# Two expert stages written out instead of looped, and expert numbers read one word at a time

## The edit

VectorE's part becomes one straight line of 113 chunks, and so does ScalarE's; their waits on semaphores compare with constants instead of registers, and their buffers are addressed by constants. The words of expert numbers are read singly: one for the chunks 0 to 5, one for 6 to 11, one for 12 to 15 of each group of 16, one chunk ahead of use. ScalarE reads a word before `hidden` of the chunk ahead of it, TensorE between `up` and `down`.

```diff
-        def expert_words(g, count, engine):
-
-            _, words = nc.values_load_multi_w_load_instructions(
-                packed[0:1, DS(g * WG, -(-count // PER))], engines=[engine], min_val=0, max_val=X ** PER - 1,
...
-            return words
-
-        def expert(words, u, engine):
-            return engine.snap(engine.to_reg((words[u // PER] >> 4 * (u % PER)) & (X - 1)), min_val=0, max_val=X - 1)
+        def expert_word(j, engine):
+
+            at = j // CU * WG + j % CU // PER
+            return nc.values_load_multi_w_load_instructions(
+                packed[0:1, at:at + 1], engines=[engine], min_val=0, max_val=X ** PER - 1,
...
+        def opens(j):
+            return j < NCH and j % CU % PER == 0
+
+        def expert(word, j, engine):
+            return engine.snap(engine.to_reg((word >> 4 * (j % CU % PER)) & (X - 1)), min_val=0, max_val=X - 1)
...
-            for j in range(LR):
-                rows_T(j + 2, j % 2)
-                hidden_low(j + 1, (j + 1) % 2)
-                result(j, j, 0, j // 2 if j >= 2 else None)
-            with dve.Fori(1, (NCH - 2) // LR) as g:
-                for u in range(LR):
-                    rows_T(g * LR + u + 2, u % 2)
-                    hidden_low(g * LR + u + 1, (u + 1) % 2)
-                    result(g * LR + u, u, g, g * (LR // 2) + u // 2)
-            for j in range((NCH - 2) // LR * LR, NCH):
+            for j in range(NCH):
                 if j + 2 < NCH:
                     rows_T(j + 2, j % 2)
                 if j + 1 < NCH:
                     hidden_low(j + 1, (j + 1) % 2)
-                result(j, j % LR, j // LR, j // 2)
+                result(j, j % LR, j // LR, j // 2 if j >= 2 else None)
...
-            with act.Fori(0, NCH // CU) as g:
-                words = expert_words(g, CU, mybir.EngineType.Activation)
-                for u in range(CU):
-                    hidden(g * CU + u, u, expert(words, u, nc.scalar))
-            hidden(NCH - 1, 0, expert(expert_words(NCH // CU, 1, mybir.EngineType.Activation), 0, nc.scalar))
+            word = expert_word(0, mybir.EngineType.Activation)
+            for j in range(NCH):
+                e = expert(word, j, nc.scalar)
+                if opens(j + 1):
+                    word = expert_word(j + 1, mybir.EngineType.Activation)
+                hidden(j, e)
...
+            word = expert_word(0, mybir.EngineType.PE)
             for j in range(-1, NCH):
-                if (j + 1) % CU == 0 and j + 1 < NCH:
-                    words = expert_words((j + 1) // CU, min(CU, NCH - j - 1), mybir.EngineType.PE)
                 if j >= 0 and j + 2 < NCH:
                     chunk_T(j + 2)
                 if j + 1 < NCH:
-                    following = expert(words, (j + 1) % CU, nc.tensor)
+                    following = expert(word, j + 1, nc.tensor)
                     up(j + 1, (j + 1) % 2, following)
+                if opens(j + 2):
+                    word = expert_word(j + 2, mybir.EngineType.PE)
                 if j >= 0:
                     down(j, j % 2, this)
                 this = following
```

More of the change, by code:

```diff
@@ L287, in prog @@
         block = ctx.enter_context(nc.Block())
-        def expert_words(g, count, engine):
-            _, words = nc.values_load_multi_w_load_instructions(
-                packed[0:1, DS(g * WG, -(-count // PER))], engines=[engine], min_val=0, max_val=X ** PER - 1,
-                skip_runtime_bounds_check_because="each word is a sum of six numbers below 16 times powers of 16, made on the chip")
-            return words
-        def expert(words, u, engine):
-            return engine.snap(engine.to_reg((words[u // PER] >> 4 * (u % PER)) & (X - 1)), min_val=0, max_val=X - 1)
+        def expert_word(j, engine):
+            at = j // CU * WG + j % CU // PER
+            return nc.values_load_multi_w_load_instructions(
+                packed[0:1, at:at + 1], engines=[engine], min_val=0, max_val=X ** PER - 1,
+                skip_runtime_bounds_check_because="each word is a sum of six numbers below 16 times powers of 16, made on the chip")[1][0]
+        def opens(j):
+            return j < NCH and j % CU % PER == 0
+        def expert(word, j, engine):
+            return engine.snap(engine.to_reg((word >> 4 * (j % CU % PER)) & (X - 1)), min_val=0, max_val=X - 1)
         def apart(engine):
@@ L1150, in _, with hidden @@
                     A.activation(split(e, m, 0), piece(e, m), ACT.Copy, scale=up2[:, m:m + 1]).then_inc(s_whi, 1)
-            def hidden(j, u, e):
+            def hidden(j, e):
                 act.wait_ge(s_eo, j + 1)
-                act.dma_start(wb2[:, u % LR, :], eb2[DS(e, 1), :].to_broadcast([128, F])).then_inc(s_wb[u % LR], 16)
+                act.dma_start(wb2[:, j % LR, :], eb2[DS(e, 1), :].to_broadcast([128, F])).then_inc(s_wb[j % LR], 16)
                 act.wait_ge(s_ffn, j + 1)
@@ L1161, in hidden @@
                     for a in range(2 * m, 2 * m + 2):
-                        A.activation(hs[:, u % 2, a * 128:(a + 1) * 128], ps[:, 2 + 4 * (u % 2) + m, (a % 2) * 128:(a % 2 + 1) * 128],
+                        A.activation(hs[:, j % 2, a * 128:(a + 1) * 128], ps[:, 2 + 4 * (j % 2) + m, (a % 2) * 128:(a % 2 + 1) * 128],
                                      ACT.Relu, bias=b1T[:, DS(e * HA + a, 1)], scale=back[:, 0:1]).then_inc(s_hs, 1)
@@ L1165, in hidden @@
                     act.wait_ge(s_hs, 4 * j + 2 * m + 2)
-                    A.activation(hT[:, u % 2, 0, part], hs[:, u % 2, part], ACT.Copy).then_inc(s_hh, 1)
-            with act.Fori(0, NCH // CU) as g:
-                words = expert_words(g, CU, mybir.EngineType.Activation)
-                for u in range(CU):
-                    hidden(g * CU + u, u, expert(words, u, nc.scalar))
-            hidden(NCH - 1, 0, expert(expert_words(NCH // CU, 1, mybir.EngineType.Activation), 0, nc.scalar))
+                    A.activation(hT[:, j % 2, 0, part], hs[:, j % 2, part], ACT.Copy).then_inc(s_hh, 1)
+            word = expert_word(0, mybir.EngineType.Activation)
[4 more added lines that the diff above has]
+                hidden(j, e)
             with act.Fori(0, NT // GR) as g:
```

## The computation

```python
gate_logits = x @ gate_w + gate_b                       # x: 6250 x 256
topk_vals, topk_idx = jax.lax.top_k(gate_logits, 2)     # 16 experts, 2 of them for each row
topk_w = jax.nn.softmax(topk_vals, axis=-1)
h = relu(einsum('bsh,ehf->bsef', x, w1) + b1)           # 256 -> 512
expert_out = einsum('bsef,efh->bseh', h, w2) + b2       # 512 -> 256
moe = sum(topk_w[..., None] * take_along_axis(expert_out, topk_idx))
```

## Baseline

| what | us |
|---|---|
| median of 3 runs (1618.55 to 1625.24) | 1624.7 |
| the profiled execution's own time | 1623.71 |
| its span in the trace | 1622.0 |
| TensorE busy, whole span | 1225.6 |
| VectorE busy, whole span | 1215.3 |
| ScalarE busy, whole span | 969.4 |
| GpSimd busy, whole span | 577.6 |

### One profiled run, no edit

How to read it: one execution, slowest core, us unless ns; L and a number is a source line. 1 busy time by engine, 2 the same in 40 slices (tenths; PEclk the granted TensorE clock), 3 DMA queues, 4 the chain that set the end, 5 groups by cost and what they waited for, 6 DMA issues and landing times.

```text
span 1622.0 us, 34486 instructions
## 1 busy us (share of the span) xinstructions
PE 1225.6 (76%) x9827; PEld 808.3 (50%) x9827; DVE 1215.3 (75%) x2052; ACT 969.4 (60%) x1989; POOL 577.6 (36%) x561
## 2 busy tenths in 40 slices
PE   3058229999999999999999976124999999999000
PEld 2045115555555555555555576123777777777000
DVE  8999977777777777777776445997677677777598
ACT  6646866666666666666666660176676667667122
POOL 2000036444444444443442026011565555554210
PEclk8579659999999999999999955576999999999555
DMA  8012441110011111111111016275443434443895
GB/s 228 0 44 81 122 146 47 40 39 28 29 40 40 38 40 40 31 35 40 40 38 32 0 61 216 89 257 173 121 122 115 117 117 121 116 116 112 279 335 183
DMA packets 112056, 156.88 MB, mean 97 GB/s; under 512 B 11780, under 2 KB 92187, under 8 KB 111844
## 3 DMA queue, kind: packets, MB, share of 16 engines
q1 hardware_dynamic: 78410, 93.81, 18.1%
q0 software_dynamic: 15936, 45.91, 9.0%
q10 hardware_dynamic: 17602, 15.87, 4.4%
HBM read 114.07 MB, written 41.46 MB: 96 GB/s over the span
## 4 chain that ended last, share of the span: by engine, by line
PE 66%; DVE 21%; DMA 5%; issue 3%; ACT 3%; SPq 1%; DVEq 0%; ACTq 0%; POOL 0%; POOLq 0%
PE ps L1270 34%; PE ps L1359 9%; PE ps L1260 9%; PE ps L1371 8%; DVE keys L644 4%; DVE keys L643 4%; PE ps L1307 2%; PE ps L1300 2%; DMA arena<-xb_d 1%; PE ps L1349 1%; DVE stats L619 1%; ACT arena L1150 1%; ACT arena L1162 1%; DVE arena L670 1%; DVE arena L976 1%
## 5 line engine op out<-in xcount | busy, mean ns | idle before, releaser
L1270 PE MATMUL ps<-arena 128*128 128x512 f16 x2548 | 654.7, 380 | 0.0
L1105 ACT ACTIVATE arena<-ps 128x512 f16<-128x512 f32 x637 | 378.8, 596 | 235.1 <-PE ps L1260 233.0
L720 DVE TENSOR_TENSOR arena<-kp,arena 128x1664 f16<-128x1664 f16 x196 | 224.6, 1146 | 121.4 <-PE ps L1260 65.5
L1270 PEld LDWEIGHTS ps<-arena 128*128 128x128 f16 x2548 | 222.8, 98 | 151.6 <-issue 1.3
L1260 PEld LDWEIGHTS ps<-arena 128*128 128x128 f16 x2548 | 196.0, 98 | 146.1 <-DVE arena L720 4.1
L1260 PE MATMUL ps<-arena 128*128 128x128 f16 x2548 | 246.7, 220 | 3.8 <-DVE arena L720 3.8
L1162 ACT ACTIVATE arena<-ps,arena,back 128x128 f32<-128x128 f32 x452 | 180.2, 449 | 114.5 <-PE ps L1359 90.0
L720 DVE TENSOR_TENSOR arena<-listed,arena 128x1664 f16<-128x1664 f16 x196 | 232.4, 1186 | 0.0
L1359 PE MATMUL ps<-arena 128*128 128x128 f16 x2712 | 195.0, 222 | 6.1 <-DVE arena L922 5.8
L1359 PEld LDWEIGHTS ps<-arena 128*128 x2712 | 174.0, 98 | 24.7 <-issue 9.0
L1371 PE MATMUL ps<-arena 128*128 x904 | 167.4, 327 | 8.1 <-DVE arena L929 7.8
(11 more groups left out here) (257 smaller groups left out, 1528.3 us busy)
## 6 DMA issues: line engine op xcount, KB each, us to landing
keys<-in_L_ffn_w_dram SPq DMA_DIRECT2D x44, 512.0 KB, 3.6
arena<-in_L_ffn_b_dram ACTq DMA_DIRECT2D x113, 128.0 KB, 3.3
arena<-y_d SPq DMA_DIRECT2D x101, 128.0 KB, 2.3
arena<-in_L_ffn_w_dram SPq DMA_DIRECT2D x16, 512.0 KB, 10.1
y_d<-arena SPq DMA_DIRECT2D x49, 128.0 KB, 1.8
yn_d<-arena SPq DMA_DIRECT2D x1, 6272.0 KB, 20.0
xb_d<-arena SPq DMA_DIRECT2D x1, 6272.0 KB, 19.9
arena<-yn_d SPq DMA_DIRECT2D x7, 896.0 KB, 8.0
```

What stands on the lines that cost most here:

```text
L720: last = V.tensor_tensor(hot[:, part, :].rearrange("p g (v w) -> p g v w", w=4), values.rearrange("p (g v w) -> p g v w", g=1, w=4).to_bro ...
L1105: A.activation(aT[:, g, :], ps[:, (u * NG + g) % 3, :], ACT.Copy).then_inc(s_at, 1)
L1270: last = T.matmul(ps[:, 3 + u, :], aT[:, g, j * 128:(j + 1) * 128], yk[:, g * 4 + j, :], start=g == j == 0, stop=g == NG - 1 and j == 3)
```

## Timing with the edit

Change in run time: -0.95%.

| | before | after |
|---|---|---|
| median, us | 1622.21 (1618.55 to 1625.24, 4 runs) | 1605.85 (1603.87 to 1607.47, 4 runs) |
| span of the profiled execution, us | 1622.0 | 1605.7 |
| first scatter after the last `result`, us | 1500.83 | 1484.81 |
| TensorE busy, us | 1225.6 | 1214.8 |

With a fourth execution of the kernel before, its median is 1622.21 us instead of the 1624.7 of three. The ratio after to before is 0.9905, with a 95% interval of 0.9885 to 0.9925: about 1% faster.

A forecast was written before the change was run, and what follows sets the result against it. TensorE was taken to set the pace in the experts' part. Waits of -12 to -13 us, nothing from VectorE's loop and +1 to -3 us for TensorE's reads summed to about -13 us: 1612 us, between 1603 and 1622.

The forecast's parts named there:

- a stop at each turn of ScalarE's loop that starves TensorE: Experts' part: at seven turns ScalarE jumps back, reads three words, forms registers; TensorE runs dry about two microseconds each.
- Its size, 12 to 13 us: Experts' part: nearly all of TensorE's 13.6 us of waiting for VectorE and ScalarE goes, -12 to -13 us.
- That writing out VectorE's loop brings nothing of its own: Experts' part: VectorE's loop turns every four chunks and causes no visible wait, so writing it out gains nothing itself.
- TensorE's reads, +1 to -3 us: Experts' part: group reads costing some 5 us give way to 22 single reads, 6 to 7 us unless queued matmuls cover them.
- The whole, 13 us forecast: Whole kernel: the sum of the terms, about -13 us, giving 1612 us.
- That the gain passes whole to the end: After the experts' part: the about -13 us reaches the end whole, as the last part starts when the last chunk is stored.
- stops for fetching the longer straight code: ScalarE and VectorE: 28 stops instead of 7, 42 us more, about 1667 us; chance 0.07 of slower by over 0.5%.

## Afterwards

### Why the prediction was right, and where its terms were off

The main cause of the 1% is that ScalarE's loop no longer jumps back. Six times in the experts' part ScalarE stood still for 2.5 to 2.7 us between the loop's branch and its next instruction, each time with a packet of code starting about 1 us behind the branch, and TensorE, which sets the pace, lost 2.9 us over two chunks that followed, 2.4 of them by the jump itself. With ScalarE alone written out, the kernel took 0.9891 of its time before (0.9869 to 0.9914), as much as or more than the whole change (0.9905, 0.9885 to 0.9925). With the loop kept but one jump back instead of six, it took 0.9916 (0.9898 to 0.9935). That the loading of code is what ScalarE waited for is read from the traces; no run changed the loading alone.

- **The mechanism forecast, a stop at each turn of ScalarE's loop that starves TensorE: right.** The forecast put it down to the jump, the read of three words and the forming of registers together. It is the jump in the main: written out but still reading three words at their first use, ScalarE gave 0.989 (0.9865 to 0.9916), the same, and with five of six jumps gone but waits and addresses still formed from registers 13.6 us of 17.7 came.
- **Its size, 12 to 13 us: too small; with ScalarE alone written out 16.4 us were measured by the medians and 17.7 by the ratio (0.0109 x 1621.55; its interval is 14 to 21).** This term took TensorE's idle time, 13.6 us in the table of waits, as the most that could be won. That table misses a part: in the second chunk behind a jump the 24 matmuls of `up` took 2.15 to 2.31 us, where the median chunk needs 1.62 (the same six chunks took 1.50 to 1.94 with ScalarE written out), and the table of busy times counts that as work. The jump alone does not stretch them: with the loop kept and its jump gone they still took 2.03 to 2.16 us, and the two chunks 3.07 and 3.66. The interval between chunks shows the full price of the loop: 5.42 and 3.76 us for the two chunks behind each jump, 3.02 and 3.25 with ScalarE written out. The forecast also spoke of seven turns; the seventh falls through in 0.07 us, and six cost something.
- **That writing out VectorE's loop brings nothing of its own: right within what can be measured.** Written out alone it gave 0.9986 (0.9971 to 1.0), 0 to 4.7 us. Its jumps cost 0.2 us each, on an engine with slack.
- **TensorE's reads, +1 to -3 us: the wrong way round in its middle.** Changed alone they cost 4 us: 1.0025 (1.0014 to 1.0037). The forecast left room for queued matmuls to cover the reads; they cover nothing. After the change each of the 21 reads of 0.30 us inside the part stands as a gap of about 0.4 us between `up` and `down`, 8.05 us together. It also took each of the old three-word reads as 0.7 us; a chunk with one took 3.74 us where others took 3.2, so an estimated 7 x 0.55 = 4 us were saved, not 5.
- **The whole, 13 us forecast and 16 measured:** a gain taken 5 us too small and a cost that was forecast as a small gain. 17.7 + 2.3 (VectorE) - 4.1 = 15.9 us, against 0.0095 x 1622.21 = 15.4 us by the ratio and 16.4 by the medians.
- **That the gain passes whole to the end: right.** From the last scatter to the end the kernel took 121.2 us before and 120.9 after.
- **The way in which it could have been slower, stops for fetching the longer straight code: did not happen.** After the change no gap above 1.5 us is left between two records of ScalarE, or of VectorE, in the experts' part between 1120 us and the last chunk, and the one queue of code whose packets changed in number, q14, carried 57 before, 40 with ScalarE alone written out, 63 with VectorE alone and 46 after the change: VectorE's longer line adds a few loads without such a stop, ScalarE's takes more away than it adds.

### What to carry to other kernels

A loop of a few long turns on an engine that is not the bottleneck can still stop the one that is (2.5 us or more for each jump back over 353 instructions, 0.24 to 0.29 us over 144 on the same engine): look in the chain for a bare "issue" piece behind the branch, and compare the stop with the slack that the buffers leave. Fewer jumps give most of it without writing everything out: 13.6 us of 17.7 here. To price such a stop, take the time from one unit of work to the next on the bottleneck engine, since waits alone leave out the stretched work behind them. On the bottleneck engine itself, read several small values in one instruction: three words cost about 0.55 us of TensorE's time, one word 0.4.

### What the runs showed of the hardware that was not expected

- The price of a jump back differed about tenfold within one kernel: 2.5 to 2.8 us on ScalarE with about 353 instructions in a turn, 0.20 to 0.23 us on VectorE with 48, and 0.24 to 0.29 us in another loop of ScalarE with 144 (15 jumps). So it is not the engine. A turn three times as long as that of 353, on ScalarE, cost 2.82 us, hardly more. The price goes with the length of the turn, though not evenly; but these loops differ in their instructions too, and no run shortened ScalarE's turn of 353. The Trainium skill's page "Runtime: NRT & Kernel Launch", section "Instruction fetch mechanics", names a window of code beyond which a taken branch has to fetch, and the trace agrees: packets of code start 0.92 to 1.01 us behind each of the six long jumps and behind none of the 15 short ones within 2 us, on the queue named q14.
- The matmuls of the second chunk behind a stop took longer, 2.15 to 2.31 us for 24 where the median chunk needs 1.62, in each of the six places. The stop is not what does it, or not alone: with the loop kept and the jump gone they took 2.03 to 2.16 us, with ScalarE written out 1.50 to 1.94. In the slow ones the matmuls start mostly 0.06, 0.06 and 0.12 us apart in turn, in the fast ones 0.056 each. Why is open.
- The time of a register read grows with its words: in the median one word took 0.28 us on ScalarE and 0.30 on TensorE after the change, three words 0.71 and 0.77 before it. With ScalarE alone written out and still reading three words, all such reads but the first took 0.81 to 0.93 us.
